# A decoder block on one core: a new order of calls in the attention and FFN stage

## The chip, the cores and the metric

One NeuronCore of a Trainium2 chip runs the whole kernel. The metric is the device time of one execution in microseconds, the median of the runs shown. The engines are TensorE (matrix products and transposes into PSUM), VectorE, ScalarE, GpSimd (which works on SBUF only in this kernel) and SyncE, which issues most transfers. Each engine works through its own list of instructions in order; semaphores tie the lists together.

## The reference

The input x is 4 x 256 tokens of 256 features. Three sublayers follow each other, each added to x and layer-normalised (a Mamba layer with a mixture of experts, cross attention to 4 x 64 context tokens with 16 heads of 128, and a feed-forward network whose activations and weights are rounded to fp8):

```python
x = _layernorm(x + _L0_attn_ref(x, ...))       # Mamba, router, 8 experts of 704, two per token
x = _layernorm(x + _L0_xattn_ref(x, ctx, ...))
x = _layernorm(x + _L0_ffn_ref(x, ...))

def _L0_xattn_ref(...):
    q = rmsnorm((hidden_states @ Wq).reshape(B, Sq, H, D), gq)
    k = rmsnorm((encoder_hidden_states @ Wk).reshape(B, Skv, H, D), gk)
    scores = jnp.einsum('bqhd,bkhd->bhqk', q, k) * scale
    attn = jax.nn.softmax(scores, axis=-1)
    return jnp.einsum('bhqk,bkhd->bqhd', attn, v).reshape(B, Sq, H * D) @ Wo

def _L0_ffn_ref(...):
    g = _qlinear(qx, sx, sc, w_gate, ...)      # fp8 rows times fp8 weights, both with scales
    u = _qlinear(qx, sx, sc, w_up, ...)
    t = jax.nn.silu(g) * u                     # then rounded to fp8 with a scale per row
    return _qlinear(qt, st, sct, w_down, ...)
```

## The kernel before

The 1024 tokens are 8 tiles of 128. After the Mamba layer and the experts (until about 444 us) comes the stage that the diff touches. First TensorE multiplies the query weights with the keys (`query_keys`, 16 products, each into one of six PSUM banks named by `QK_BANKS`; ScalarE copies each out in `take_qk`), so that the scores of a tile come straight from x. VectorE adds the experts' results to x and normalises it; TensorE transposes x in four quarters (`transpose_result`, banks `X1_BANKS`), and ScalarE copies them (`take_result`).

Then each tile t goes through the same calls, and each of the four compute engines has a list of these calls, written out for all 8 tiles, that sets the order:

- TensorE: `queries_of(t, g)` makes the four groups of queries, which are needed only for their mean squares; `scores_of`; `transpose_probs`; `values_of`; `transpose_tokens`; `gate_of_tokens`, `up_of_tokens`; `transpose_hidden`; `down`. `keep_busy(n)` makes n products that nobody reads.
- ScalarE: `mean_squares` of each query group, `exponential`, the copies of the transposed tiles (`take_transposed_probs`, `take_tokens`, `take_hidden`), `scale_tokens`, `silu_of`, `scale_hidden`, and `normalise_early`, the last layer norm of tiles 0 to 3.
- VectorE: `add_epsilon`, `take_scores` (subtracts the maximum while it reads PSUM), `scale_scores` (times the reciprocal root of the mean squares), `softmax`, `add_attention` (with the variance), `scale_of_tokens`, `round_tokens`, `take_gate`, `take_up` (both read PSUM), `scale_of_hidden`, `round_hidden`, `add_result`; for the end `variances`, `shift_of_output`, `normalise_output`. The products of gate and up of tiles 6 and 7 are VectorE's too.
- GpSimd: `query_rstd` and `tile_rstd` (powers of -0.5 of the query squares and of the variance), `rstd` for the output, and `product` (gate times up, both in SBUF) of tiles 0 to 5.

A call waits for its inputs and for its buffers. PSUM is shared: banks 0 and 1 take the query groups in turn, 2 and 3 scores or gates, 4 and 5 transposed probabilities or ups, 6 the values and the results of down, 7 the transposed tokens and hidden tiles. `bank_free` (L2234) makes a call wait until the earlier users of its bank, in the order of TensorE's list, have been read. SyncE stores the output in three parts, tiles 0 to 3 after `normalise_early`, then tiles 4 to 6 and tile 7, in this order.

## Time and profile before

| | us |
|---|---|
| runs shown, median (lowest to highest) | 630.56 (630.09 to 634.25) |
| profiled execution, its own time | 634.27 |
| its span, first to last instruction | 632.5 |

| busy in the span | us | share |
|---|---|---|
| TensorE, products | 588.6 | 93% |
| VectorE | 467.8 | 74% |
| ScalarE | 387.0 | 61% |
| GpSimd | 301.6 | 48% |

The shares are means over stages with different limits; the stage that is changed lies between 444 us and the end. In the order of time of an engine, the number in front of a row is its start in us from the start of the span and the next its length; then come engine, line, operation, tiles and shapes, and how many instructions are merged. Successive instructions of one engine overlap a little, so the length of a call is best read as the difference of two starts. An idle time in square brackets lies ahead of the row and names what ended it.

### The profile page before, as it was taken

Reading aid. Unit: us, or ns where it says so; the run is one execution under the profiler, and the core shown is the slowest. Engines: PE = TensorE matmul, PEld = TensorE weight load, DVE = VectorE, ACT = ScalarE, POOL = GpSimd, SP = SyncE. Lnnn points to the kernel's source line nnn. Section 1 sums busy time; section 2 is a strip of 40 time slices with the busy share of each in tenths; the row PEclk is TensorE's granted clock in tenths of the full one; section 3 lists DMA queues with packets and bytes.
Section 4 is the critical chain, followed back from the end, with each engine's and each line's share of the span. In section 5 each row is a group of like instructions: output and inputs, shape, how many; then the busy total and the mean of one; then the engine's idle time right before and its main releaser. Section 6 shows DMA issues by size and latency. Waiting matters only on the chain.

```text
span 632.5 us, 11059 instructions
## 1 busy us (share of the span) xinstructions
PE 588.6 (93%) x3696; PEld 445.2 (70%) x3696; DVE 467.8 (74%) x786; ACT 387.0 (61%) x881; POOL 301.6 (48%) x244
## 2 busy tenths in 40 slices
PE   6999779989899999999999999999999999999873
PEld 3653579988898888597788778779854655555631
DVE  5979999999999985544544552563536699899996
ACT  4579899999999956623222222231555577758642
POOL 7023589999999993123333333353222231515110
PEclk9999799999999999999999999999999999999988
DMA  8001561211211108244432432351410000000100
GB/s 286 1 2 36 142 243 52 67 51 57 61 51 58 43 2 308 91 188 171 171 107 98 171 112 92 123 183 62 151 59 0 1 2 0 2 0 2 34 1 33
DMA packets 18434, 52.43 MB, mean 83 GB/s; under 512 B 3873, under 2 KB 9648, under 8 KB 16721
## 3 DMA queue, kind: packets, MB, share of 16 engines
q1 hardware_dynamic: 15344, 42.36, 19.2%
q0 software_dynamic: 2752, 7.34, 3.9%
q10 hardware_dynamic: 288, 2.10, 0.9%
q8 instruction: 27, 0.44, 0.3%
q14 instruction: 23, 0.18, 0.1%
HBM read 47.13 MB, written 4.67 MB: 82 GB/s over the span
## 4 chain that ended last, share of the span: by engine, by line
PE 63%; DVE 16%; ACT 13%; issue 5%; DMA 2%; POOL 0%; DVEq 0%; POOLq 0%; ACTq 0%
PE ps L2189 11%; ACT arena L703 7%; PE ps L2267 6%; PE ps L2197 6%; ACT arena L718 3%; PE ps L1972 3%; PE ps L1957 3%; PE ps L2251 3%; PE ps L1806 3%; PE ps L2217 2%; PE ps L2006 2%; PE ps L2129 2%; PE ps L1815 2%; PE ps L1959 2%; DVE arena L1320 2%
## 5 line engine op out<-in xcount | busy, mean ns | idle before, releaser
L473 POOL TENSOR_TENSOR arena<-arena 128x1024 f32<-128x1024 f32 x63 | 147.3, 2378 | 4.1 <-DVE arena L1320 3.8
L1320 DVE TENSOR_TENSOR_SCAN arena<-arena,ps 128x1024 f32<-128x1024 f32 x64 | 143.4, 2279 | 4.8 <-ACT arena L703 1.3
L703 ACT ACTIVATE arena<-arena,a_neg 128x510 f32<-128x510 f32 x128 | 84.8, 713 | 1.9 <-DVE arena L1320 1.7
L2189 PEld LDWEIGHTS ps<-arena 128*128 128x128 f32 x660 | 75.5, 192 | 3.9 <-issue 3.1
L2189 PE MATMUL ps<-arena 128*128 128x128 f32 x660 | 77.4, 277 | 0.1
L1957 PE MATMUL ps<-ident,arena 128*128 128x128 f32 x384 | 65.0, 279 | 10.0 <-ACT arena L714 9.0
L1972 PE MATMUL ps<-ident,arena 128*128 128x128 f32 x512 | 67.3, 273 | 2.6 <-DVE arena L1329 1.8
L914 ACT ACTIVATE arena<-ps 128x256 f32<-128x256 f32 x45 | 17.3, 384 | 82.5 <-PE ps L2189 82.5
L718 ACT ACTIVATE arena<-arena,b_tok 128x512 f32<-128x512 f32 x96 | 65.0, 712 | 0.0
L1972 PEld LDWEIGHTS ps<-ident,arena 128*128 128x128 f32 x512 | 57.8, 141 | 4.0 <-DVE arena L1329 1.3
L2267 PE MATMUL ps<-arena 128*128 128x512 f32 x128 | 59.2, 596 | 1.6 <-ACT arena L942 1.2
L1957 PEld LDWEIGHTS ps<-ident,arena 128*128 128x128 f32 x384 | 46.0, 143 | 14.7 <-ACT arena L714 13.3
L1959 PE MATMUL ps<-arena 128*128 128x128 f32 x256 | 50.2, 278 | 0.0
L552 POOL TENSOR_TENSOR q_rs<-q_ms,neg_half 128x16 f32<-128x16 f32 x8 | 23.3, 2918 | 51.3 <-DVE q_ms L1562 51.3
L942 ACT ACTIVATE arena<-ps 128x128 f32<-128x128 f32 x128 | 33.5, 282 | 22.1 <-PE ps L2267 22.0
L2197 PE MATMUL ps<-arena 128*128 128x256 f32 x180 | 41.3, 379 | 0.0
L2267 PEld LDWEIGHTS ps<-arena 128*128 128x128 f32 x128 | 23.1, 190 | 23.8 <-issue 21.0
L523 POOL DMA_INDIRECT moe_out<-arena,result_now x23 | 24.1, 1047 | 32.8 <-DVE arena L1507 20.9
L1959 PEld LDWEIGHTS ps<-arena 128*128 128x128 f32 x256 | 39.4, 194 | 0.0
L1499 DVE TENSOR_TENSOR arena<-arena,ps 128x256 f32<-128x256 f32 x30 | 12.6, 421 | 35.1 <-ACT arena L914 34.2
L2197 PEld LDWEIGHTS ps<-arena 128*128 128x128 f32 x180 | 33.0, 190 | 3.9
L490 POOL DMA_INDIRECT arena<-hn_rows,row_now x23 | 25.4, 1106 | 18.2 <-POOL row_now L508 18.2
(315 smaller groups left out, 1150.5 us busy)
## 6 DMA issues: line engine op xcount, KB each, us to landing
arena<-in_w_moe SPq DMA_DIRECT2D x8, 2176.0 KB, 9.0
arena<-c_dram SPq DMA_DIRECT2D x32, 256.0 KB, 3.2
arena<-in_w_o ACTq DMA_DIRECT2D x1, 2048.0 KB, 12.8
arena<-in_w_qT SPq DMA_DIRECT2D x1, 2048.0 KB, 9.9
arena<-in_w_q SPq DMA_DIRECT2D x1, 2048.0 KB, 8.0
arena<-moe_out SPq DMA_DIRECT2D x8, 256.0 KB, 4.6
x<-in_x SPq DMA_DIRECT2D x2, 512.0 KB, 4.6
...
```

Of the source, the lines that this page charges most:

```text
L473: pool.tensor_tensor(in_chunks(hC[unit % 3]), in_chunks(h[unit % 3]), c_bc[:, m % C_BUFS, :].unsqueeze(1).to_broadcast([P, 2, HALF]), ALU. ...
L490: pool.indirect_dma_start(row_in, None, hn_rows[:, :], bass.IndirectOffsetOnAxis(index, 0)).then_inc(s["ld_rows"], 16)
L703: ins = nc.scalar.activation(dA_b[:, unit % 2, 2 * k:2 * k + 2, 1:], dt_b[:, c, 2 * half:2 * half + 2, 1:], ACT.Exp, scale=a_neg[:, c, n:n ...
L718: nc.scalar.activation(sdtx[m % 2][:, i, :], dtxT[:, HALF_TILES * half + i, :], ACT.Identity, scale=b_tok[:, HALF_TILES * half + i, n:n + ...
L942: ins = nc.scalar.activation(q_junk[:, g % 2, hd * DH:(hd + 1) * DH], ps[:, g % 2, hd * DH:(hd + 1) * DH], ACT.Square, scale=float(DH) ** ...
L1320: nc.vector.tensor_tensor_scan(h[unit % 3], dA[:, k, :], ps[:, 2 * k:2 * k + 2, :].rearrange("p a b -> p (a b)"), 0.0, ALU.mult, ALU.add). ...
L1957: ins = nc.tensor.transpose(dst, sdtx[m % 2][:, i, c * P:(c + 1) * P], ident[:, :])
L1959: ins = nc.tensor.matmul(dst, dtxT[:, HALF_TILES * half + i, c * P:(c + 1) * P], b_diag[m % 2], start=True, stop=True)
L1972: return nc.tensor.matmul(ps[:, bank, c * P:(c + 1) * P], part, ident[:, :], start=first, stop=last, is_transpose=ADD_TRANSPOSED, skip_gro ...
L2189: ins = nc.tensor.matmul(ps[:, bank, c * P:(c + 1) * P], w13[:, k, chunk * P:(chunk + 1) * P], xT[:, k, :], start=(k == 0), stop=(k == KD ...
L2197: ins = nc.tensor.matmul(ps[:, 6, 0:D], hid[:, c, :], w2[:, c, :], start=(c == 0), stop=(c == FCH - 1))
L2267: ins = nc.tensor.matmul(ps[:, g % 2, :], tokens(t, k), w_q[:, k, g * HALF:(g + 1) * HALF], start=(k == 0), stop=(k == KD - 1))
```

## The change

All calls stay, with their work; what changes is mostly their order in the four lists.

- `QK_BANKS`: the second eight query-key products take banks 5, 6, 7 in turn instead of 7, 5, 6.
- `X1_BANKS` and `transpose_result`: quarters 1, 2 and 3 of x all go to bank 4 (before: 1, 4, 4), and each waits for the copy of the quarter before it. The first query group no longer waits for the copy of the second quarter.
- `q_junk`: the squares of tile 0 are written to another place.
- `take_up(0)` now also waits for the scales' load, as `take_gate(0)` does, since it now runs first.
- GpSimd: the products stand later against the powers; the output's `rstd` moves behind `tile_rstd(5)`.
- ScalarE: `normalise_early` moves to the end of the list.
- TensorE, VectorE, ScalarE: the calls of the tiles interleave in another way. `scores_of(7)` and `transpose_probs(5)` come ahead of the last two query groups, gate, up and down of earlier tiles behind them; the 13 fillers are 1, 8, 2, 1, 1 instead of 2, 4, 4, 2, 1.

The diff, with its indentation shortened and a part of ScalarE's list left out:

```diff
--- before.py
+++ after.py
@@ -170,7 +170,7 @@
 kT = view(147, [HEADS, KVT])
 w_qT, w_q = view(0, [HEADS, D]), view(163, [KD, HEADS * DH])
 qk = [view(40.5, [BATCH, HEADS, KV]), view(123, [BATCH, HEADS, KV])]
-x1T, q_junk = view(179, [KD, T]), view(157, [2, HALF])
+x1T, q_junk = view(179, [KD, T]), [view(139, [2, HALF])] + [view(157, [2, HALF])] * (TILES - 1)
 shift, soft, pT = view(16.5, [2, HEADS, KV]), view(24.5, [2, HEADS, KV]), view(0, [2, PAIRS, P])
 gqk = sb("gqk", [P, 1])
 k_ms = sb("k_ms", [P, 2 * HEADS])
@@ -262,8 +262,8 @@
 SCALES_READY_AT, ROWS_LANDED_AT = 3, 8
 QUARTERS = range(4)
 pair_of = lambda q: slice(2 * q, 2 * q + 2)
-QK_BANKS = [2 + (QK_AT + n) % 6 for n in range(PAIRS)] + [5 + n % 3 for n in range(PAIRS, 2 * PAIRS)]
-X1_BANKS = (0, 1, 4, 4)
+QK_BANKS = [2 + (QK_AT + n) % 6 for n in range(PAIRS)] + [5 + (n + 1) % 3 for n in range(PAIRS, 2 * PAIRS)]
+X1_BANKS = (0, 4, 4, 4)
 CONV_TURNS = (((0, 0),), ((1, 0),), ((2, 0), (3, 0)), ((0, 1), (1, 1)), ((2, 1), (3, 1)))
 
 def tap_added(c, half, k):
@@ -567,21 +567,21 @@
 tile_rstd(0)
 query_rstd(2)
 tile_rstd(1)
+query_rstd(3)
 product(0)
-query_rstd(3)
-product(1)
 tile_rstd(2)
 query_rstd(4)
-product(2)
+product(1)
 tile_rstd(3)
 query_rstd(5)
+product(2)
 tile_rstd(4)
 product(3)
 query_rstd(6)
-rstd("eps5", "rstd_out", 1, OUT_PARTS[0])
 query_rstd(7)
 product(4)
 tile_rstd(5)
+rstd("eps5", "rstd_out", 1, OUT_PARTS[0])
 tile_rstd(6)
 tile_rstd(7)
 product(5)
@@ -939,7 +939,7 @@
         if g == 0 and t >= 2:
             act.wait_ge(s["q_rstd"], t - 1)
         for hd in range(4):
-            ins = nc.scalar.activation(q_junk[:, g % 2, hd * DH:(hd + 1) * DH], ps[:, g % 2, hd * DH:(hd + 1) * DH], ACT.Square,
+            ins = nc.scalar.activation(q_junk[t][:, g % 2, hd * DH:(hd + 1) * DH], ps[:, g % 2, hd * DH:(hd + 1) * DH], ACT.Square,
                                        scale=float(DH) ** -0.5, accum_out=q_ms[:, t % 2, 4 * g + hd:4 * g + hd + 1])
         ins.then_inc(s["q_squared"], 1)
 
@@ -995,9 +995,8 @@
 take_result(0)
 take_result(1)
 take_result(2)
-mean_squares(0, 0, 1, 2)
+mean_squares(0, 0, 1, 2, 3)
 take_result(3)
-mean_squares(0, 3)
 mean_squares(1, 0, 1)
 exponential(0)
 mean_squares(1, 2, 3)
@@ -1006,85 +1005,83 @@
 mean_squares(2, 0)
 exponential(1)
 mean_squares(2, 1, 2)
+scale_tokens(0)
 take_transposed_probs(1, 0)
 take_transposed_probs(1, 1)
-scale_tokens(0)
 mean_squares(2, 3)
 take_tokens(0)
-mean_squares(3, 0)
 exponential(2)
-silu_of(0)
-mean_squares(3, 1, 2)
+mean_squares(3, 0, 1, 2)
 scale_tokens(1)
-scale_hidden(0)
-take_tokens(1)
 mean_squares(3, 3)
 take_transposed_probs(2, 0)
 take_transposed_probs(2, 1)
 mean_squares(4, 0)
+silu_of(0)
+exponential(3)
+mean_squares(4, 1)
+scale_hidden(0)
+mean_squares(4, 2, 3)
+take_tokens(1)
+scale_tokens(2)
+take_transposed_probs(3, 0)
+take_hidden(0)
+take_transposed_probs(3, 1)
+mean_squares(5, 0)
+exponential(4)
+take_tokens(2)
+mean_squares(5, 1)
 silu_of(1)
-take_hidden(0)
-exponential(3)
...
 scale_tokens(3)
 take_transposed_probs(4, 1)
-mean_squares(6, 1)
+mean_squares(5, 3)
+silu_of(2)
 take_tokens(3)
+mean_squares(6, 0)
+take_hidden(1)
+scale_hidden(2)
+scale_tokens(4)
+mean_squares(6, 1, 2)
+silu_of(3)
+exponential(5)
+mean_squares(6, 3)
 take_hidden(2)
-silu_of(3)
-mean_squares(6, 2)
-scale_tokens(4)
-exponential(5)
 scale_hidden(3)
-mean_squares(6, 3)
 mean_squares(7, 0)
 take_tokens(4)
 mean_squares(7, 1)
-take_hidden(3)
-mean_squares(7, 2)
 exponential(6)
-mean_squares(7, 3)
 take_transposed_probs(5, 0)
 take_transposed_probs(5, 1)
-silu_of(4)
-normalise_early()
+take_hidden(3)
+mean_squares(7, 2, 3)
 take_transposed_probs(6, 0)
 take_transposed_probs(6, 1)
+silu_of(4)
 exponential(7)
 scale_hidden(4)
+take_transposed_probs(7, 0)
+take_transposed_probs(7, 1)
 scale_tokens(5)
-take_transposed_probs(7, 0)
+scale_tokens(6)
 take_tokens(5)
-take_transposed_probs(7, 1)
+take_hidden(4)
+take_tokens(6)
 silu_of(5)
-take_hidden(4)
-scale_tokens(6)
+silu_of(6)
+scale_hidden(5)
 scale_tokens(7)
-take_tokens(6)
-scale_hidden(5)
 take_tokens(7)
-silu_of(6)
-take_hidden(5)
 scale_hidden(6)
 silu_of(7)
+take_hidden(5)
 take_hidden(6)
 scale_hidden(7)
 take_hidden(7)
+normalise_early()
 
 @block.vector
 def _(dve):
@@ -1605,6 +1602,8 @@
 
 def take_up(t):
     dve.wait_ge(s["ff_psum"], 2 * t + 2)
+    if t == 0:
+        dve.wait_ge(s["ld_idx"], 112)
     if t >= 2:
         dve.wait_ge(s["prod_done"], t - 1)
     nc.vector.scalar_tensor_tensor(in_two(up_s[:, t % 2, :]), ps[:, 4:6, 0:FF // 2], xscale[:, t:t + 1], in_two(scale_rows[1]),
@@ -1674,92 +1673,92 @@
 scale_of_tokens(0)
 round_tokens(0)
 add_epsilon(2)
+take_scores(3)
+scale_scores(2)
 add_attention(1)
-scale_scores(2)
-take_gate(0)
-take_up(0)
 softmax(2)
 scale_of_tokens(1)
-scale_of_hidden(0)
+take_up(0)
+take_gate(0)
 round_tokens(1)
-take_scores(3)
-round_hidden(0)
 add_epsilon(3)
-take_gate(1)
-take_up(1)
 scale_scores(3)
 add_attention(2)
+scale_of_hidden(0)
+softmax(3)
+round_hidden(0)
+add_epsilon(4)
+scale_of_tokens(2)
+take_scores(4)
+scale_scores(4)
+round_tokens(2)
+add_result(0)
+take_gate(1)
+softmax(4)
+take_up(1)
+add_attention(3)
+take_gate(2)
 scale_of_hidden(1)
-scale_of_tokens(2)
-add_result(0)
-round_tokens(2)
+scale_of_tokens(3)
 round_hidden(1)
-softmax(3)
-take_scores(4)
-add_epsilon(4)
-add_result(1)
-take_gate(2)
-scale_scores(4)
+round_tokens(3)
+add_epsilon(5)
+take_scores(5)
 take_up(2)
-softmax(4)
-add_attention(3)
-scale_of_hidden(2)
-add_epsilon(5)
-scale_of_tokens(3)
-round_hidden(2)
-round_tokens(3)
-take_scores(5)
 scale_scores(5)
 add_attention(4)
+scale_of_hidden(2)
+scale_of_tokens(4)
 take_gate(3)
 take_up(3)
-scale_of_tokens(4)
-add_result(2)
+round_hidden(2)
 round_tokens(4)
+add_result(1)
+take_scores(6)
 scale_of_hidden(3)
-take_scores(6)
-round_hidden(3)
 add_epsilon(6)
 softmax(5)
+add_result(2)
+scale_scores(6)
+round_hidden(3)
+softmax(6)
+take_scores(7)
+add_epsilon(7)
+add_result(3)
 take_gate(4)
-scale_scores(6)
 take_up(4)
-add_result(3)
+scale_scores(7)
 variances("bn5", "eps5", OUT_PARTS[0])
-add_epsilon(7)
-softmax(6)
-shift_of_output()
-take_scores(7)
-scale_scores(7)
 add_attention(5)
 scale_of_hidden(4)
+softmax(7)
+add_attention(6)
 scale_of_tokens(5)
-softmax(7)
+scale_of_tokens(6)
 round_tokens(5)
-add_attention(6)
 round_hidden(4)
+round_tokens(6)
 take_gate(5)
-scale_of_tokens(6)
+take_up(5)
 add_attention(7)
-take_up(5)
-scale_of_tokens(7)
-add_result(4)
-round_tokens(6)
-scale_of_hidden(5)
-round_tokens(7)
 take_gate(6)
 take_up(6)
-round_hidden(5)
+add_result(4)
+scale_of_hidden(5)
+scale_of_tokens(7)
 product(6)
 scale_of_hidden(6)
+round_tokens(7)
+round_hidden(5)
+take_gate(7)
 take_up(7)
-take_gate(7)
 round_hidden(6)
 product(7)
 scale_of_hidden(7)
 add_result(5)
 round_hidden(7)
 add_result(6)
+shift_of_output()
 variances("bn5", "eps5", OUT_PARTS[1])
 add_result(7)
 variances("bn5", "eps5", OUT_PARTS[2])
@@ -2220,9 +2219,8 @@
 
 def transpose_result(q):
     pe.wait_ge(s["x_normed"], 2 * q + 2)
-    if q >= 2:
+    if q:
         pe.wait_ge(s["kv_out"], QK_AT + QK_BANKS.index(X1_BANKS[q]) + 1)
-    if q > 2:
         pe.wait_ge(s["x1T_done"], q)
     for k in range(KD):
         for i in range(2):
@@ -2257,7 +2255,6 @@
 
     for g in groups:
         if 4 * t + g == 0:
-            pe.wait_ge(s["x1T_done"], 2)
             pe.wait_ge(s["ld_o"], 32)
         if g == 0:
             pe.wait_ge(s["x1T_done"], t // 2 + 1)
@@ -2340,97 +2337,94 @@
 transpose_result(0)
 transpose_result(1)
 transpose_result(2)
-queries_of(0, 0, 1, 2)
+queries_of(0, 0, 1, 2, 3)
 transpose_result(3)
-queries_of(0, 3)
 scores_of(0)
 queries_of(1, 0, 1)
 scores_of(1)
 queries_of(1, 2, 3)
 scores_of(2)
 transpose_probs(0)
-queries_of(2, 0, 1)
+queries_of(2, 0)
 values_of(0)
-queries_of(2, 2)
+queries_of(2, 1, 2, 3)
 transpose_probs(1)
-queries_of(2, 3)
+scores_of(3)
 values_of(1)
 transpose_tokens(0)
-queries_of(3, 0)
+queries_of(3, 0, 1)
 gate_of_tokens(0)
 up_of_tokens(0)
-queries_of(3, 1, 2)
-scores_of(3)
-queries_of(3, 3)
-transpose_tokens(1)
+queries_of(3, 2, 3)
 transpose_probs(2)
 queries_of(4, 0)
+values_of(2)
+queries_of(4, 1, 2)
+transpose_tokens(1)
+queries_of(4, 3)
+scores_of(4)
+transpose_hidden(0)
+transpose_probs(3)
+queries_of(5, 0)
+down(0)
 gate_of_tokens(1)
 up_of_tokens(1)
-values_of(2)
-transpose_hidden(0)
-queries_of(4, 1, 2)
-down(0)
-scores_of(4)
+queries_of(5, 1)
 transpose_tokens(2)
-queries_of(4, 3)
-transpose_hidden(1)
-queries_of(5, 0)
-down(1)
-transpose_probs(3)
-queries_of(5, 1)
+values_of(3)
 gate_of_tokens(2)
 queries_of(5, 2)
+transpose_probs(4)
+queries_of(5, 3)
+scores_of(5)
 up_of_tokens(2)
-values_of(3)
-queries_of(5, 3)
-transpose_probs(4)
-queries_of(6, 0, 1)
-scores_of(5)
+values_of(4)
 transpose_tokens(3)
-values_of(4)
+queries_of(6, 0)
 gate_of_tokens(3)
 up_of_tokens(3)
-transpose_hidden(2)
-queries_of(6, 2)
-down(2)
+transpose_hidden(1)
+queries_of(6, 1, 2)
+down(1)
 scores_of(6)
 queries_of(6, 3)
+transpose_hidden(2)
 queries_of(7, 0)
+down(2)
+queries_of(7, 1)
 transpose_tokens(4)
-queries_of(7, 1)
+scores_of(7)
+transpose_probs(5)
+queries_of(7, 2)
 transpose_hidden(3)
+queries_of(7, 3)
+down(3)
+transpose_probs(6)
 gate_of_tokens(4)
 up_of_tokens(4)
-queries_of(7, 2)
-down(3)
-queries_of(7, 3)
-transpose_probs(5)
-scores_of(7)
 values_of(5)
-transpose_probs(6)
 values_of(6)
 pe.wait_ge(s["q_squared"], 4 * TILES)
-keep_busy(2)
+keep_busy(1)
 transpose_probs(7)
+values_of(7)
 transpose_tokens(5)
 gate_of_tokens(5)
-values_of(7)
 transpose_hidden(4)
 up_of_tokens(5)
-down(4)
-keep_busy(4)
 transpose_tokens(6)
 gate_of_tokens(6)
 up_of_tokens(6)
+down(4)
+keep_busy(8)
 transpose_tokens(7)
 gate_of_tokens(7)
 up_of_tokens(7)
 transpose_hidden(5)
+keep_busy(2)
 down(5)
-keep_busy(4)
 transpose_hidden(6)
-keep_busy(2)
+keep_busy(1)
 down(6)
 keep_busy(1)
 transpose_hidden(7)
```

## Rows read from the trace of the kernel before

**Rows 1.** Busy us (xinstructions) by stretch: TensorE, its loads, VectorE, ScalarE, GpSimd; clock, DMA.

```profile
463.00:578.00 115.00, 112.64 (x407) 62.04 (x408) 88.82 (x149) 72.82 (x304) 32.51 (x18) 1.00 0.00 1
...
600.00:628.00 28.00, 18.82 (x84) 9.12 (x84) 26.54 (x57) 12.09 (x21) 3.77 (x4) 0.94 0.00 1
628.00:632.50 4.50, 0.00 (x0) 0.00 (x0) 0.00 (x0) 0.00 (x0) 0.00 (x0) 0.51 0.34 117
```

**Rows 2.** Order of time, TensorE, head of the stage (columns as told above).

```profile
454.26 7.38 PE L2217 MATMUL ps<-arena 128*128 128x128 f32 x64 [0.87 <-ACT arena L925]
461.48 1.47 PE L2229 MATMUL ps<-ident,x 128*128 128x128 f32 x12
463.31 5.42 PE L2267 MATMUL ps<-arena 128*128 128x512 f32 x12 [0.35 <-ACT arena L930]
```

**Rows 3.** Order of time, TensorE, around the last query group.

```profile
572.34 0.50 PE L2322 MATMUL ps<-ident,arena 128*128 128x128 bf16 x6
572.67 1.36 PE L2304 MATMUL ps<-arena 128*128 128x352 bf16 x8
573.87 1.88 PE L2267 MATMUL ps<-arena 128*128 128x512 f32 x4
...
576.24 1.88 PE L2267 MATMUL ps<-arena 128*128 128x512 f32 x4
577.96 1.04 PE L2280 MATMUL ps<-ident,arena 128*128 128x128 f32 x8
578.83 3.60 PE L2251 MATMUL ps<-arena 128*128 128x512 f32 x8
582.27 3.62 PE L2289 MATMUL ps<-arena 128*128 128x256 f32 x16
```

**Rows 4.** Order of time, VectorE, 566 to 585 us.

```profile
566.43 0.88 DVE L1623 TENSOR_REDUCE tmax<-arena 128x1 f32<-128x704 f32 x1
...
567.61 1.20 DVE L1552 TENSOR_REDUCE top<-ps 128x16 f32<-128x1024 f32 x1
...
569.99 0.88 DVE L1633 SCALAR_TENSOR_TENSOR arena<-arena 128x704 f32<-128x704 f32 x1
...
574.48 0.89 DVE L1604 TENSOR_TENSOR arena<-ps,arena 128x704 f32<-128x704 f32 x1
575.27 1.22 DVE L1558 TENSOR_TENSOR arena<-arena,q_rs 128x1024 f32<-128x1024 f32 x1
576.41 0.95 DVE L1610 SCALAR_TENSOR_TENSOR arena<-ps,xscale,arena 128x704 f32<-128x704 f32 x1
577.27 0.49 DVE L1642 SCALAR_TENSOR_TENSOR ps<-ps,tscale,arena 128x256 f32<-128x256 f32 x1
...
579.33 0.17 DVE L1562 TENSOR_SCALAR q_ms<-q_ms 128x16 f32<-128x16 f32 x1
...
584.99 1.22 DVE L1558 TENSOR_TENSOR arena<-arena,q_rs 128x1024 f32<-128x1024 f32 x1
```

**Rows 5.** Order of time, GpSimd, 522 to 603 us.

```profile
522.61 1.67 POOL L563 TENSOR_TENSOR arena<-arena 128x704 f32<-128x704 f32 x1
...
579.37 1.01 POOL L541 TENSOR_TENSOR rs<-ms,neg_half 128x4 f32<-128x4 f32 x1 [4.50 <-DVE ms L1519]
580.35 2.90 POOL L552 TENSOR_TENSOR q_rs<-q_ms,neg_half 128x16 f32<-128x16 f32 x1
...
601.22 1.72 POOL L563 TENSOR_TENSOR arena<-arena 128x704 f32<-128x704 f32 x1 [0.40 <-issue]
```

**Rows 6.** Order of time, VectorE, passes beside and without a product of GpSimd.

```profile
522.74 2.62 DVE L1558 TENSOR_TENSOR arena<-arena,q_rs 128x1024 f32<-128x1024 f32 x1 [1.44 <-POOL q_rs L552]
...
597.74 0.42 DVE L1585 TENSOR_TENSOR arena<-x,up_mask 128x256 f32<-128x256 f32 x1
...
601.44 1.78 DVE L1585 TENSOR_TENSOR arena<-x,up_mask 128x256 f32<-128x256 f32 x1
```

**Rows 7.** Order of time, ScalarE, the early normalising.

```profile
582.38 2.06 ACT L991 ACTIVATE x<-x,ms,rs 128x256 f32<-128x256 f32 x4
```

17 lines of the change are left out of this document (2 added, 15 removed).

## The prediction

> **What bounds the kernel now.** I looked first at the busy time by stretch of the last stage, which is all that the diff touches [rows 1]. The reader is to see two different bounds there. From 463 to 578 us TensorE is busy 112.64 of 115 us while VectorE is busy 88.82: TensorE bounds this part, and it stands still for only 2.36 us of it, of which 0.31 lie before its first query product at 463.31. From 600 to 628 us VectorE is busy 26.54 of 28 us and TensorE, filler products included, only 18.82: VectorE bounds the end. Whatever a new order does in the first part is hidden unless it makes TensorE wait less or more; in the second part it must take work or waits away from VectorE.
>
> The second view was TensorE's order of time at the head of the stage [rows 2] and around its last query group [rows 3]. Differences of two start times give the length of a call: six transposes of a hidden tile 0.33 us (572.34 to 572.67), gate and up of one tile 1.20, one query group 1.72 (576.24 to 577.96), down 0.65 (573.87 to 576.24, less a query group), transposed probabilities 0.87, scores 3.44. The last query group of tile 7 ends at 577.96.
>
> The third view was VectorE's order of time [rows 4], read the same way: scale_of_hidden 1.18, take_scores 2.38, round_hidden with a softmax 4.49 (569.99 to 574.48, a 0.08 us add_epsilon between them), take_gate 0.79, scale_scores 1.14, take_up 0.86, add_result with the variances of four tiles behind it 2.06 (577.27 to 579.33), of which I give those variances, five tiny passes, 0.6 and add_result 1.44. It leads to the point where the two bounds meet. The squares of the last query group let add_epsilon(7) go at 579.33; GpSimd first does the reciprocal root of the output (1.01 us) and then that of the queries (2.90 us) [rows 5]; scale_scores(7) starts at 584.99. From there to the end VectorE works through its queue almost without a pause. So the end is the start of scale_scores(7), plus what VectorE has left, plus the stores.
>
> **The change part by part.** First the head. The query-key products stop for 0.87 us between their two halves, since both sides of that seam use bank 7 [rows 2]. With the new turn of the banks product 8 meets a bank that was read three products earlier; copies keep pace with products, so the stop goes: -0.87, and the products end at 460.77 instead of 461.64. But x is now transposed through bank 4 three times in a row, and each time but the first waits for the copy of the one before. Four transposes are 0.49 us (1.47 for twelve). A copy with its two hand-overs is shown by no row alone: TensorE stood 0.35 us for one that was well under way, which is the bound below, and 0.87 us at the seam for one that began about when TensorE came to it, which is the nearest row; half as much again, 1.3, is my bound above. So 460.77 + 3 x 0.49 + 2 x 0.87 = 463.98, against 463.31: +0.67 for all that follows (bounds: -0.4 and +1.5).
>
> Second, what TensorE does before the last query group. The new order puts scores(7) and transpose_probs(5) in front of it (3.44 + 0.87) and gate, up (1.20) and down(3) (0.65) behind it: +2.46. Against this stands TensorE's waiting. Going through the new lists call by call with the lengths above, I find every bank and every input there in time, but for some 0.2 us before down(2), whose input is copied behind the squares of the group just before it. So of the 2.36 - 0.31 = 2.05 us of waits nothing but 0.2 stays. The last query group then ends at 577.96 + 0.67 + 2.46 - 2.05 + 0.2 = 579.2.
>
> Third, scale_scores(7). From the end of that group to add_epsilon(7) it takes 1.37 us now (577.96 to 579.33), giving 580.6. The root of the output stands behind tile_rstd(5) on GpSimd, so its 1.01 us leave this path, and 2.90 us with two hand-overs bring scale_scores(7) to 583.6: 1.4 earlier than 584.99, though the query group is 1.2 later. Is VectorE there? scores(6) ends 14.5 us before the last query group does (five query groups 8.6, scores 3.44, transposed probabilities 0.87, two hidden tiles transposed 0.66, one tile of tokens, two transposes instead of six, 0.1, down 0.65 and its wait): 564.7. From then VectorE has take_scores(6), scale_of_hidden(3), softmax(5), add_result(2), scale_scores(6), round_hidden(3), softmax(6), take_scores(7): 2.38 + 1.18 + 2.7 + 1.44 + 1.14 + 1.8 + 2.7 + 2.38 = 15.7, so it comes to add_epsilon(7) at 580.4 if it never waits, and is through add_result(3), take_gate(4) and take_up(4) (3.09) at 583.6 or 583.7. Three queues meet within 0.2 us; there is no slack in any.
>
> Fourth, what VectorE has left. The calls behind scale_scores(7) are those of before, with the variances of the first four tiles (0.6) and shift_of_output (0.15) added, which ran ahead of it: +0.75. One pass that a product of GpSimd held up goes: the 128x256 product at 601.44 took 1.78 us where the same pass took 0.42 at 597.74 [rows 5, 6]: a product of GpSimd had begun at 601.22. That is -1.36. product(5) now runs beside take_gate, take_up and add_result, which read PSUM. New is a wait of add_attention(5): values(5) ends at about 579.2 + 0.65 + 0.87 + 1.20 + 3.6 = 585.5 (the pass of values at 582.27 is 3.62 long), and VectorE would be free at 585.3: +0.2, or +0.7 where up(4) waits for the copy of the probabilities; I take +0.5. Sum -0.1.
>
> Fifth, the end. normalise_early (four ScalarE passes, 2.06 us [rows 7]) goes behind take_hidden(7), where ScalarE has nothing else; it runs beside VectorE's last add_result and normalising, so at nothing, and it would cost its 2.06 us only if it were later than these. But SyncE stores the parts in turn, and now the first 512 KB go out with the last 512 KB. After 628 us the transfers took 0.34 of 4.5 us, 1.5 us for the 0.53 MB of the last two parts [rows 1]. The first part is issued about 1.2 us ahead of the others, so of its 1.5 us some 0.3 remain (bounds 0 and 1.5).
>
> The rest I cost at nothing: the other scratch tile for the squares of tile 0 is the same work; the wait that take_up(0) gains is the one that take_gate(0) already carries, and both now run later. The number of filler products is 13 in both. The first part's delayed passes (scale_scores(3) took 2.62 us instead of 1.22 beside a product [rows 5, 6]) go too, but there TensorE covers them.
>
> Sum against the profiled execution (span 632.5, its own time 634.27): -1.4 - 0.1 + 0.3 = -1.2. The median of the runs shown is 630.56, 3.7 below that execution, and I move the difference to it: **629.4 us**.
>
> **The rivals.** *The collision moves to the worst place.* query_rstd(7) releases scale_scores(7) and lets product(4) start on GpSimd at the same moment; before, at 522.61 and 522.74, just this pair cost scale_scores 1.4 us (2.62 against 1.22) [rows 5, 6]. For it: silu(4) is ready within 0.2 us of that moment by my count. Against it: by that count VectorE is first. Price +1.4: 630.8. The Trainium skill (SBUF — State Buffer, Who interferes with whom) says that the pass that starts first holds the port shared by VectorE and GpSimd for its whole length and the other stands; by it the time would be 629.4 with VectorE first and 630.8 with GpSimd first. The trace agrees, 1.67 us of product and 1.40 us of delay.
>
> *VectorE comes late, slower than before.* Place: the queue from take_scores(6) to add_epsilon(7). It has no slack, and softmax(5), softmax(6) and round_hidden(3) wait in it for ScalarE, whose calls are queued behind squares of later query groups. In the first part VectorE now idles 26.2 of 115 us [rows 1], 23%; that share on 15.7 us of work is 4.7 us. Then scale_scores(7) starts at 588.3, 3.3 later than before, and the end is 4.7 above the forecast: 634.1. From 1.2 us of such waiting on, the kernel is no longer faster. Against it: in the old order much of the idling was for scores that TensorE had not yet made, and here they lie ready.
>
> *More than I count.* With the short hand-overs at the head (-1.0 against my sum), no wait for values(5) (-0.5), VectorE's pauses of the old end gone (28 - 26.54: -1.5) and the store hidden (-0.3): 626.1. Against it: VectorE's own 15.7 us queue holds scale_scores(7) at 583.6 even if TensorE is early, so the first term hardly counts.
>
> **How the numbers follow.** Forecast 0.45 (628 to 630.5), collision 0.15 (630 to 631.5), late VectorE 0.25 (630.6 to 638), more 0.15 (623.5 to 628). The forecast is the likeliest of them. One per cent, about what a measurement of this kernel can tell from no change (its three runs lie 0.7% apart), is 6.3 us. To be over 1% faster is beyond the sum of all gains and has 0.04; to be over 1% slower needs 7.5 us of waiting in a queue that should have none, a third or so of that rival: 0.09; the rest, 0.87, is within 1%. The range leaves out a tenth at either side: 625.5 to 635.0; the forecast's own is 628 to 630.5.
>
> **What would show it.** Right: the first query group starts near 464.0; TensorE's waits from there to the last query group are under 0.5 us; that group ends near 579.2 and scale_scores(7) starts near 583.6 with a length of 1.2; no VectorE pass behind it is longer than its kind; the last stores move about 1 MB. Wrong: scale_scores(7) at 2.6 us (the collision), idle time of VectorE between take_scores(6) and take_scores(7) (the late queue), TensorE standing for a bank or a transposed tile in the middle tiles, which my walk through the lists would have missed, or a gap between VectorE's last pass and the last stores.

## The result and the profile after

| | before | after |
|---|---|---|
| median of 20 runs each, us | 631.00 | 629.05 |
| lowest to highest | 629.48 to 635.32 | 627.74 to 632.08 |
| ratio of the times, 95% interval | | 0.9963 [0.9951, 0.9976] |
| profiled execution, its own time | 634.27 | 629.13 |
| its span | 632.5 | 627.4 |

The kernel is 0.37% faster: inside the 1% that the forecast counted as no change, but resolved by so many runs. Forecast: 629.4. That the two medians lie only 0.35 us apart is in part luck: the forecast stood on a median of 630.56 from three runs of before; from the 631.00 of twenty its -1.2 would have given 629.8.

The spans differ by 5.1 us, and most of that is not the change. The first query-key product, where the changed stage begins, starts at 446.08 us before and at 442.81 after, with nothing changed ahead of it. So all that follows is counted **from the start of that product**, "stage time"; a stretch of after is 3.27 us earlier in span time than its like of before. The stage, to the end of the span, took 186.42 us before and 184.59 after: -1.83, near the -1.95 of the medians. The first query-key products and VectorE's last pass in before:

```profile
446.08 7.31 PE L2217 MATMUL ps<-arena 128*128 128x128 f32 x64
...
626.47 1.37 DVE L1524 TENSOR_SCALAR x<-x,mv,rs 128x256 f32<-128x256 f32 x4
```

| stage time, us | before | after | forecast moved it by | measured |
|---|---|---|---|---|
| first query group starts | 17.23 | 17.59 | +0.67 | +0.36 |
| last query group ends | 131.88 | 132.17 | +1.2 | +0.29 |
| scale_scores(7) starts | 138.91 | 136.82 | -1.4 | -2.09 |
| VectorE's last pass ends | 181.76 | 179.88 | -1.5 | -1.88 |
| end of the span | 186.42 | 184.59 | -1.2 | -1.83 |

Busy time by stretch of after, the first row the like of the first of [rows 1], the second the end behind VectorE's last passes:

```profile
459.73:574.73 115.00, 114.80 (x412) 63.54 (x413) 86.07 (x149) 73.00 (x303) 31.42 (x18) 1.00 0.00 1
624.73:627.40 2.67, 0.00 (x0) 0.00 (x0) 0.00 (x0) 0.00 (x0) 0.00 (x0) 0.50 0.21 70
```

TensorE's standing in this stretch went from 2.36 us to 0.20, all of it ahead of the first query group. Its head and its last query group in order of time, answering to [rows 2, 3]:

```profile
442.81 14.46 PE L2216 MATMUL ps<-arena 128*128 128x128 f32 x128
457.10 0.60 PE L2227 MATMUL ps<-ident,x 128*128 128x128 f32 x4
458.53 0.63 PE L2227 MATMUL ps<-ident,x 128*128 128x128 f32 x4 [0.83 <-ACT arena L930]
459.93 0.63 PE L2227 MATMUL ps<-ident,x 128*128 128x128 f32 x4 [0.78 <-ACT arena L930]
460.40 4.89 PE L2264 MATMUL ps<-arena 128*128 128x512 f32 x11
...
573.20 1.94 PE L2264 MATMUL ps<-arena 128*128 128x512 f32 x4
574.98 0.82 PE L2327 MATMUL ps<-arena 128*128 128x256 bf16 x6
```

The 128 query-key products run without a stop; instead there are two stops of 0.8 us, for the copies of quarters 0 and 1. VectorE and GpSimd around scale_scores(7), answering to [rows 4, 5]:

```profile
576.37 0.17 DVE L1559 TENSOR_SCALAR q_ms<-q_ms 128x16 f32<-128x16 f32 x1
...
578.57 0.94 DVE L1609 SCALAR_TENSOR_TENSOR arena<-ps,xscale,arena 128x704 f32<-128x704 f32 x1
579.63 1.23 DVE L1555 TENSOR_TENSOR arena<-arena,q_rs 128x1024 f32<-128x1024 f32 x1
580.77 0.38 DVE L1514 BATCH_NORM_AGGREGATE mv<-bn 128x2 f32<-128x6 f32 x4
581.18 1.24 DVE L1516 TENSOR_SCALAR ms<-mv 128x4 f32<-128x4 f32 x1
582.34 0.41 DVE L1572 TENSOR_TENSOR x<-x,ps 128x256 f32<-128x256 f32 x1
```

```profile
576.63 2.90 POOL L552 TENSOR_TENSOR q_rs<-q_ms,neg_half 128x16 f32<-128x16 f32 x1 [9.31 <-DVE q_ms L1559]
579.68 2.71 POOL L563 TENSOR_TENSOR arena<-arena 128x704 f32<-128x704 f32 x1 [0.16 <-ACT arena L969]
...
599.01 1.68 POOL L563 TENSOR_TENSOR arena<-arena 128x704 f32<-128x704 f32 x1 [0.34 <-ACT arena L969]
```

The queues meet as forecast: the root of the queries ends at 579.53, VectorE's take_up(4) at 579.51. scale_scores(7) takes its normal 1.23 us (1.22 or 1.23 also in the seven kernels below that keep this order), and product(4), which starts 0.05 us after it, is the one held up (2.71 us against 1.68). But two rows further on in VectorE's list a pass over 128x4 elements, the last of the variances, takes 1.24 us.

### The profile page after: what moved, and what is told of

It is laid out like the page before. It is cut to its first block, busy times and chain, and to the rows that moved or that the text cites. A ratio compares the mean times of both kernels' runs of the same rounds, so it can differ in the third digit from the quotient of the medians.

```text
span 627.4 us, 11061 instructions
## 1 busy us (share of the span) xinstructions
PE 583.9 (93%) x3696; PEld 443.2 (71%) x3696; DVE 463.2 (74%) x786; ACT 387.4 (62%) x881; POOL 300.1 (48%) x244
## 4 chain that ended last, share of the span: by engine, by line
PE 69%; ACT 13%; DVE 11%; issue 4%; DMA 2%; DVEq 0%; POOLq 0%; ACTq 0%
PE ps L2188 11%; PE ps L2264 9%; ACT arena L703 7%; PE ps L2196 6%; PE ps L2249 4%; ACT arena L718 3%; PE ps L1971 3%; PE ps L2286 3%; PE ps L1956 3%; PE ps L2128 3%; PE ps L2216 2%; PE ps L2005 2%; PE ps L1805 2%; PE ps L1814 2%; PE ps L1958 2%
```

## The experiments

Ratios are against runs of the kernel before on the same chip; where none is given, the kernel ran once, with its profile. The tables' stage times are those of each kernel's own profile, one each. How far they can be trusted shows where the lists are the same: from the first query group to the end of the last one, after and its variants except e3_scores7 take 114.56 to 114.58 us, and from scale_scores(7) to the last pass before and e5_banks, which share that part, take 42.85 and 42.75. So a tenth of a microsecond in the tail says nothing.

**The head (e1_head, e5_banks).** Two edits stand in the head: the turn of the query-key banks, and x transposed through bank 4 three times. e1_head is after with the old `X1_BANKS` and their waits; e5_banks is before with nothing but the new turn.

```diff
--- e1_head against after
-X1_BANKS = (0, 4, 4, 4)
+X1_BANKS = (0, 1, 4, 4)
...
-    if q:
+    if q >= 2:
         pe.wait_ge(s["kv_out"], QK_AT + QK_BANKS.index(X1_BANKS[q]) + 1)
+    if q > 2:
         pe.wait_ge(s["x1T_done"], q)
...
+    if 4 * t + g == 1:
+        pe.wait_ge(s["x1T_done"], 2)
--- e5_banks against before
-... [5 + n % 3 for n in range(PAIRS, 2 * PAIRS)]
+... [5 + (n + 1) % 3 for n in range(PAIRS, 2 * PAIRS)]
```

> The changed kernel, but the quarters of x go to banks 0, 1, 4, 4 as in the kernel before (the new turn of the query-key banks stays), and only the second query group waits for the copy of the second quarter. Theory (TensorE carries the stage from its head to the last query group, and the other queues follow it): the two stops of TensorE between the transposes in the changed kernel, 0.83 and 0.78 us, go, the first query group starts 1.5 to 1.8 us earlier counted from the first query-key product, and the end comes as much earlier: 627.3 against 629.05, ratio to the kernel before 0.9935 to 0.994. Rival (VectorE's queue holds scale_scores(7) by itself): the first query group is as much earlier, scale_scores(7) and the end by less than 0.5, ratio 0.9955 to 0.9965.

> The kernel before, with nothing but the new turn of the query-key banks (5, 6, 7). Theory (TensorE carries the stage): the stop of 0.87 us between the halves goes and the end comes 0.7 to 1.1 us earlier, ratio 0.998 to 0.999. Rival (the gain at the head is lost later, in TensorE's waits or VectorE's queue): the first query group starts 0.9 earlier, the end does not move, ratio 0.9995 to 1.0005.

| | first query group | last query group ends | stage ends | ratio [95%] |
|---|---|---|---|---|
| before | 17.23 | 131.88 | 186.42 | |
| e5_banks | 16.12 | 130.78 | 185.20 | 0.9985 [0.9958, 1.0011] |
| after | 17.59 | 132.17 | 184.59 | 0.9963 [0.9951, 0.9976] |
| e1_head | 15.89 | 130.46 | 182.79 | 0.9945 [0.9921, 0.9968] |

TensorE at the head of e1_head, in order of time:

```profile
443.51 14.46 PE L2216 MATMUL ps<-arena 128*128 128x128 f32 x128
457.80 1.76 PE L2228 MATMUL ps<-ident,x 128*128 128x128 f32 x12
459.40 6.17 PE L2267 MATMUL ps<-arena 128*128 128x512 f32 x14
```

The new turn alone is worth 1.11 us at the first query group; bank 4 for quarters 1 to 3, with its waits, costs 1.70, more than that. What the head wins or loses arrives at the end unchanged: 1.70 becomes 1.80, 1.11 becomes 1.22. TensorE carries the stage rigidly down to its last query group, as the theory had it; the rival of e1_head fell (scale_scores(7) comes at 135.10, 1.72 earlier than in after). So the changed kernel holds two opposite edits, and the one in `X1_BANKS` costs about as much as the whole change gained. The intervals of the runs of e1_head and after overlap, and that of e5_banks holds 1; that e1_head is better than after, and e5_banks better than before, rests on the stage times.

**The held-up pass behind scale_scores(7) (e2_var).** The variances of tiles 0 to 3 go behind add_attention(5), out of the way of product(4).

```diff
 scale_scores(7)
-variances("bn5", "eps5", OUT_PARTS[0])
 add_attention(5)
+variances("bn5", "eps5", OUT_PARTS[0])
```

> The changed kernel, with the variances of tiles 0 to 3 behind add_attention(5) on VectorE. Theory (the pass of 128x4 in these variances, 1.24 us where its kind takes 0.17, stands for product(4) of GpSimd, and it held up add_attention(5) by 0.6 us, the rest being hidden by the wait for values(5)): the pass takes 0.2 us, values(6) starts 0.6 earlier, and the end comes 0.4 to 0.7 earlier, ratio 0.995 to 0.9955. Rival (the time is VectorE's standing for values(5), or the pass is slow for another reason): the pass stays long or the end does not move, ratio 0.996 to 0.9965.

Measured: ratio 0.9968 [0.9943, 0.9993], stage 184.40, only 0.19 below after (0.4 to 0.7 was expected). VectorE in order of time:

```profile
582.22 1.23 DVE L1555 TENSOR_TENSOR arena<-arena,q_rs 128x1024 f32<-128x1024 f32 x1
584.33 0.42 DVE L1572 TENSOR_TENSOR x<-x,ps 128x256 f32<-128x256 f32 x1 [0.88 <-PE ps L2286]
...
585.93 0.17 DVE L1516 TENSOR_SCALAR ms<-mv 128x4 f32<-128x4 f32 x1
```

The pass takes 0.17 instead of 1.24, as expected, yet most of the gain did not come. VectorE now stands 0.88 us for values(5). In stage time add_attention(5) starts at 138.93 instead of 139.53, 0.60 earlier, but the variances, which had filled part of that wait, now come behind it and take 0.48 (585.53 to 586.01). So of the 1.07 of hold-up 0.47 had lain over a wait that was there anyway, and most of the other 0.60 went to the new place of the variances.

**The place of scores(7) (e3_scores7).** scores(7) goes behind the last query group on TensorE, and VectorE's add_epsilon(7), take_scores(7), scale_scores(7) follow each other, ahead of add_result(3), take_gate(4), take_up(4).

```diff
--- TensorE, then VectorE
 transpose_tokens(4)
-scores_of(7)
 transpose_probs(5)
...
 queries_of(7, 3)
+scores_of(7)
...
-take_scores(7)
 add_epsilon(7)
+take_scores(7)
+scale_scores(7)
 add_result(3)
 take_gate(4)
 take_up(4)
-scale_scores(7)
```

> The changed kernel, with the scores of tile 7 made behind the last query group again, as in the kernel before, and taken behind add_epsilon(7); scale_scores(7) then follows at once, add_result(3), take_gate(4) and take_up(4) behind it. Theory (the gain of the new order is that scores(7) lie ready, so VectorE does not stand for them): the last query group ends 3.4 us earlier, but VectorE stands 1 to 1.4 us before take_scores(7), and the end is 0.8 to 1.4 later than in the changed kernel: ratio 0.9975 to 0.9985. Rival (the last query group alone sets scale_scores(7)): the end is as early as or earlier than in the changed kernel, ratio 0.996 or less.

Measured: ratio 1.0001 [0.9977, 1.0024]: all of the gain is gone. Stage 188.28, 3.7 above after, of which 0.57 is a later first query group (VectorE's normalised x came later in this execution). Its waits (us in total, times, longest), VectorE's from 560 to 585 us and TensorE's longest from 463 to 600:

```profile
DVE top L1549 <- PE ps L2249: 2.7, 2, 2.1
DVE q_ms L1559 <- ACT arena L942: 1.0, 1, 1.0
...
PE ps L2319 <- DVE arena L1637: 1.7, 2, 1.4
```

The last query group ends only 1.6 us earlier with the head taken off, not the expected 3.4, since TensorE stood 1.7 us for round_hidden (L1637). scale_scores(7) itself is no later than in after once the head is taken off (137.33 - 0.57 = 136.76), but VectorE has stood 2.1 + 1.0 us to get there, and the 3.09 us of add_result(3), take_gate(4) and take_up(4) are now behind it: from scale_scores(7) to the last pass 46.30 us instead of 43.06. The direction was expected, the size not: the early scores(7) is worth some 3 us, because it lets VectorE do other work while the last query group and its root are made. The root is not what scale_scores(7) waits for here: it ends at 579.05 (576.15 and 2.90), and scale_scores(7) starts at 580.65, behind take_scores(7).

**The late store (e4_early), and with the head (e7_head_early).** normalise_early goes back ahead, behind silu_of(6), with shift_of_output behind scale_of_tokens(6).

```diff
 silu_of(6)
+normalise_early()
 scale_hidden(5)
...
-normalise_early()
...
 scale_of_tokens(6)
+shift_of_output()
 round_tokens(5)
...
-shift_of_output()
```

> The changed kernel, with the early normalising moved back from the end of ScalarE's list to behind silu_of(6), and shift_of_output on VectorE to behind scale_of_tokens(6), so that the first 512 KB of the output are stored long before the last. Theory (the late store costs nothing, since 1.5 us of transfers begin ahead of the others): the time from VectorE's last pass to the end stays at 4.6 to 4.7 us and the stage as it is, 184.5 us from the first query-key product. Rival (the last stores stand behind the first, as the forecast's term of 0.3 us and its bound of 1.5 have it): that time falls to 4.4 or less, the stage by 0.3 or more.

> The changed kernel with the quarters of x in banks 0, 1, 4, 4 (1.8 us earlier in the stage in the run with this alone) and the early normalising moved back from the end of ScalarE's list. Theory (the first is worth 1.8 us, the second nothing): 182.7 us from the first query-key product to the end, ratio to the kernel before 0.993 to 0.9945. Rival (the store is worth something too): 182.4 or less, ratio 0.9925 or less.

From VectorE's last pass to the end of the span: 4.66 us before, 4.71 after, 4.72 in e4_early, whose first part was stored long ago (its stage: 184.77, of which 0.13 is a later head). The stores and the last pass of after, SyncE's queue and VectorE in order of time:

```profile
621.29 2.06 SPq L369 DMA_DIRECT2D out<-x  x3
```
```profile
621.32 1.37 DVE L1521 TENSOR_SCALAR x<-x,mv,rs 128x256 f32<-128x256 f32 x4
```

So 512 KB more in the last store cost nothing that can be seen. e7_head_early ends its stage at 182.81, as e1_head does and as expected, and has the lowest median: 627.61 us, ratio 0.9948 [0.9928, 0.9968]. By its stage it beats both kernels; against the kernel before the runs say so too, against after their intervals overlap.

**One held-up pass of the first part (e6_swap, e13_swap_fill).** In before, add_attention(2) is put ahead of scale_scores(3), so that product(1) falls beside add_attention's wait for TensorE. e13_swap_fill has two more fillers behind down(4).

```diff
--- e6_swap against before; e13_swap_fill has both
-scale_scores(3)
 add_attention(2)
+scale_scores(3)
...
 down(4)
-keep_busy(4)
+keep_busy(6)
```

> The kernel before, with add_attention(2), which reads PSUM, ahead of scale_scores(3) on VectorE, so that product(1) of GpSimd no longer meets scale_scores(3). Theory (in TensorE's part of the stage a held-up VectorE pass is hidden): scale_scores(3) takes 1.2 to 1.4 us instead of 2.62, VectorE is about 1 us ahead there, and the stage ends as before, 186.2 to 186.6 us from the first query-key product when its head takes as long. Rival (these collisions are what the new order takes away and earns): the stage ends 0.7 to 1.4 us earlier.

> The kernel before with add_attention(2) ahead of scale_scores(3), which brought scale_scores(7) 0.72 us forward but the end 1.19 back, now with 6 fillers behind down(4) instead of 4. Theory (the pass that product(1) held up cost 0.7 us, through the rounded tokens that TensorE waited for; the late end of that run was TensorE's half clock): scale_scores(7) stays 0.7 earlier than in the kernel before, the granted clock stays at 1.00 through 606 to 618 us, and the stage ends at 185.5 to 185.9, with a head as long as in the kernel before. Rival (the swap itself disturbs the tail): 186.4 or later with the clock at 1.00.

| | scale_scores(3) takes | last query group ends | scale_scores(7) starts | stage ends |
|---|---|---|---|---|
| before | 2.62 | 131.88 | 138.91 | 186.42 |
| e6_swap | 1.22 | 131.17 | 138.19 | 187.61 |
| e13_swap_fill | 1.22 | 131.15 | 138.18 | 185.60 |

The pass falls to its normal length, and scale_scores(7) starts 0.7 us earlier. TensorE had not covered the held-up pass; it had waited for what came behind it, the rounded tokens of tile 2 (L1593). Their transposes, first in before, then in e6_swap:

```profile
531.49 0.28 PE L2297 MATMUL ps<-ident,arena 128*128 128x128 bf16 x2 [0.54 <-DVE arena L1593]
```
```profile
529.80 0.28 PE L2297 MATMUL ps<-ident,arena 128*128 128x128 bf16 x2
```

In stage time that is 85.41 and 84.71: 0.70 earlier, the whole of what reaches scale_scores(7). But e6_swap's end is 1.19 later. Busy time by stretch and TensorE's order of time in e6_swap, and VectorE's only wait from 584 us on (us in total, times, longest):

```profile
610.00:612.00 2.00, 0.95 (x8) 0.63 (x8) 1.90 (x5) 0.90 (x2) 0.00 (x0) 0.52 0.00 0
612.00:614.00 2.00, 2.00 (x8) 1.24 (x6) 1.90 (x3) 1.97 (x3) 0.00 (x0) 0.50 0.00 0
```
```profile
611.66 1.44 PE L2330 MATMUL ps<-arena 128*128 128x256 bf16 x6 [1.05 <-ACT arena L985]
612.89 5.59 PE L2336 MATMUL ps<-arena 128*128 128x512 f32 x8
618.32 0.50 PE L2322 MATMUL ps<-ident,arena 128*128 128x128 bf16 x6
```
```profile
DVE arena L1633 <- ACT arena L978: 2.1, 1, 2.1
```

TensorE's granted clock, 1.00 up to 610 us (2.4 GHz), is at its half level (1.2 GHz) from 610 to 616, behind a stretch from 602.7 us on in which it stood five times (1.73, 0.48, 0.94, 0.88 and 1.05 us). The fillers in its list then take 5.59 us instead of 3.60, and the transposes of the hidden tile 6 stand behind them; ScalarE copies these before it scales hidden tile 7, and VectorE waits 2.1 us for that. In e13_swap_fill, with two fillers more in the place of the stop of 1.73, the same stretch reads:

```profile
610.00:612.00 2.00, 1.14 (x8) 0.87 (x9) 1.92 (x4) 1.40 (x2) 0.00 (x0) 1.00 0.00 0
...
611.52 3.60 PE L2336 MATMUL ps<-arena 128*128 128x512 f32 x8
```

The clock stays at 1.00, VectorE does not wait, and the 0.73 us won at scale_scores(7) arrive as 0.82 at the end (0.72 as 0.72 against e10_fill below, which has the same fillers). Each of the two ran once, and that the fillers are what kept the clock is not shown: e5_banks has the same five stops as e6_swap, and its clock stays at 1.00 through them:

```profile
602.32 0.29 PE L2297 MATMUL ps<-ident,arena 128*128 128x128 bf16 x2 [1.73 <-DVE arena L1593]
```
```profile
608.00:610.00 2.00, 0.95 (x12) 0.74 (x10) 1.90 (x5) 1.06 (x2) 0.00 (x0) 1.00 0.00 0
```

**Two fillers more alone (e10_fill).** In before, `keep_busy(6)` for `keep_busy(4)` behind down(4), as above.

> The kernel before, with 6 fillers behind down(4) instead of 4, which fills the 1.74 us in which TensorE stands before the transposed tokens of tile 6. Theory of the clock: the granted clock stays at 1.00 through 606 to 618 us or falls later and shorter, the stage ends as in the profile of before or up to 0.5 earlier (there VectorE did not wait for TensorE), but the slow executions get rarer: median 0.5 to 1.5 us below the kernel before, ratio 0.9975 to 0.9995. Rival: the fillers only stand in the way of the transposed tokens, ratio 1.000 to 1.003.

Measured: 631.07 us (12 runs), ratio 1.0011 [0.9994, 1.0029], stage 186.32. Before itself has a dip in its tail:

```profile
608.00:610.00 2.00, 1.52 (x7) 0.74 (x6) 2.00 (x4) 1.91 (x4) 0.00 (x0) 0.50 0.03 8
```

With the fillers it is gone, and the end moves by 0.10, no more than between before and e5_banks, whose tail has the same list and no dip. So this dip, behind which VectorE did not come to wait for TensorE, cost nothing that can be told. The expected gain in the median did not come: the ratio lies where the rival had it, though the fillers held nothing up.

**Fewer fillers (e11_less).** After, with `keep_busy(4)` instead of `keep_busy(8)` behind down(4).

> The changed kernel, with 4 fillers behind down(4) instead of 8, as many as the kernel before has there. Theory (the fillers keep TensorE at its upper clock through the tail, and the tail's waits grow when it falls): between the last filler and the transposed tokens of tile 7 TensorE stands some 4 us instead of 1.12, its granted clock falls to 0.5 for some us behind that, VectorE waits for gate(7), up(7) or a hidden tile, and the stage ends 0.5 to 3 us later than 184.6; ratio to the kernel before 0.998 to 1.001. Rival (VectorE's queue covers TensorE's clock in the tail): clock lower, stage 184.4 to 184.9, ratio 0.9955 to 0.997.

Measured: 630.20 us (12 runs), ratio 0.9989 [0.9970, 1.0008]; stage 185.29, 0.70 above after. TensorE from the fillers on, first of after, then of e11_less, and behind them the busy time of e11_less by stretch:

```profile
598.65 7.03 PE L2333 MATMUL ps<-arena 128*128 128x512 f32 x16
606.81 0.29 PE L2294 MATMUL ps<-ident,arena 128*128 128x128 bf16 x2 [1.12 <-DVE arena L1590]
607.57 1.37 PE L2301 MATMUL ps<-arena 128*128 128x352 bf16 x8 [0.48 <-ACT arena L965]
```
```profile
596.75 3.60 PE L2333 MATMUL ps<-arena 128*128 128x512 f32 x8
604.91 0.40 PE L2294 MATMUL ps<-ident,arena 128*128 128x128 bf16 x2 [4.56 <-DVE arena L1590]
605.78 2.53 PE L2301 MATMUL ps<-arena 128*128 128x352 bf16 x8 [0.48 <-ACT arena L965]
```

```profile
602.00:604.00 2.00, 0.00 (x0) 0.00 (x0) 1.90 (x5) 0.89 (x3) 0.00 (x0) 0.61 0.00 0
604.00:606.00 2.00, 0.61 (x3) 0.26 (x4) 1.93 (x5) 0.38 (x1) 0.00 (x0) 0.50 0.00 0
```

While TensorE stands for 4.56 us (600.35 to 604.91) the granted clock of e11_less falls, as its busy time by stretch shows, and it is 0.50 until 608 us; gate and up of tile 7 take 2.53 us instead of 1.37, and VectorE waits 0.6 and 0.3 us for them. In after the clock stays at 1.00 there and VectorE has neither wait. The four fillers that the change adds at this place, which I had costed at nothing, are worth 0.70 us in the stage; the runs point the same way (0.9989 against 0.9963), though their intervals overlap. The mean granted clock of the runs does too: a median of 0.986 in the twelve of e11_less, 0.989 in those of before on the same chip, 0.991 in the twenty of after.

**The old collision put back (e9_collide, e12_collide_fill).** In after, scale_of_tokens(7) goes ahead of add_result(4), where product(5) is running; e12_collide_fill has also 11 fillers instead of 8.

```diff
 take_up(6)
+scale_of_tokens(7)
 add_result(4)
 scale_of_hidden(5)
-scale_of_tokens(7)
...
-keep_busy(8)
+keep_busy(11)
```

> The changed kernel, with scale_of_tokens(7), whose passes work on SBUF, ahead of add_result(4) in VectorE's tail, so that it meets product(5) of GpSimd; the three calls hold the same work. Theory (a pass that a product holds up in VectorE's tail is paid in full at the end): one pass of scale_of_tokens(7) takes about 1 us longer than its 0.4, and the stage ends 0.8 to 1.1 us later, 185.4 to 185.7 us from the first query-key product. Rival (the tail has waits that swallow it): the pass is as long, the stage ends less than 0.3 later.

> The changed kernel with scale_of_tokens(7) ahead of add_result(4), so that it meets product(5), as in the run that ended 3.84 us later, now with 11 fillers behind down(4) instead of 8, which fill the 3.02 us in which TensorE stood in that run. Theory (of the 3.84 us the held-up pass and the wait for the buffer of product(6) are 0.8 and 1.05, the rest is TensorE at half clock): the granted clock stays at 1.00, VectorE no longer waits for gate(7), up(7) and down(7), and the stage ends 1.6 to 2.2 us later than 184.6, at 186.2 to 186.8. Rival (the order alone costs all): 188 or more.

VectorE and TensorE of e9_collide in order of time:

```profile
598.97 1.20 DVE L1581 TENSOR_SCALAR x<-x,mv,tile_rs 128x256 f32<-128x256 f32 x1
...
604.99 0.89 DVE L1617 TENSOR_TENSOR arena<-arena 128x704 f32<-128x704 f32 x1 [1.05 <-ACT arena L976]
```
```profile
608.03 0.39 PE L2294 MATMUL ps<-ident,arena 128*128 128x128 bf16 x2 [3.02 <-DVE arena L1590]
608.90 2.53 PE L2301 MATMUL ps<-arena 128*128 128x352 bf16 x8 [0.48 <-ACT arena L965]
```

The collision itself is there and small: L1581 takes 1.20 us instead of 0.40. But the stage ends at 188.43, 3.84 later, where 0.8 to 1.1 was expected. The new place also made product(6) wait 1.05 us for ScalarE, and by then TensorE had stood 3.02 us: its clock falls to 0.50, gate and up of tile 7 take twice as long, and VectorE waits for TensorE and ScalarE four times more (0.6, 0.3, 0.8, 0.6). e12_collide_fill, with the clock at 1.00 through the tail, ends at 186.69, and at 186.48 with its 0.21 us of later head taken off: about half of the 3.84 was TensorE at half clock; the 1.9 that are left are the collision's 0.8 and the 1.0 us wait of product(6). Each of the two ran once.

## Why the prediction was right, and where its steps were not

**Head: +0.67 forecast, +0.36 measured.** Right in kind. Without the seam the products end 1.11 us earlier, not 0.87: the stop that the row shows was not the whole price of a bank that is not free (the next paragraph says what a stop costs beside its idle time). The three transposes ahead of the first query group take 3.30 us from the first transpose to the first query (457.10 to 460.40), 3.21 by my sum; the stops were 0.83 and 0.78, near the 0.87 that I took from the nearest row. My reason for the first of them was not quite right: quarter 0 lies in bank 0, so quarter 1 does not meet it in bank 4 (and quarter 3 comes only behind the first query groups), and this stop is the wait for the copy of the quarter before that the new code puts ahead of quarter 1 too. How much of the 1.70 of e1_head is bank 4 and how much this wait, no run shows.

**TensorE up to the last query group: +0.6 of its own forecast, -0.1 measured.** From the first query group to the end of the last one it took 114.65 us before and 114.58 after. 2.46 us of work came in, and the waits of 2.05 went altogether; the 0.2 before down(2) was not there either. That leaves 0.5, and it lies in how I priced a stop: the lengths of calls as differences of starts, the waits as the idle times listed. Calls that follow each other overlap, and a stop costs that overlap too: the one of 0.54 us ahead of the transposed tokens of tile 2 was worth 0.70 when it went (531.49 in before, 529.80 in e6_swap). The 2.05 us are three stops; at 0.16 each, an estimate from this one, they make up the 0.5. That every input would be there in time was the riskiest claim, and it held.

**scale_scores(7): -1.4 forecast, -2.09 measured.** From the end of the last query group to scale_scores(7) it takes 4.65 us instead of 7.03; by my steps 4.4. The rest of the difference is the query group in front of it. The new path is the forecast one: the queries' root follows add_epsilon(7) at once, from 576.63 to 579.53. But the old path I had read wrongly. In before the queries' root ends at 583.25 (580.35 and 2.90 [rows 5]), 1.74 us ahead of scale_scores(7) at 584.99, so neither it nor the root of the output ahead of it set that start. What set it was scores(7), which TensorE made behind the last query group [rows 3] and VectorE took as soon as it was there:

```profile
582.47 1.23 DVE L1552 TENSOR_REDUCE top<-ps 128x16 f32<-128x1024 f32 x1 [0.22 <-PE ps L2251]
```

The 7.03 us are the transposed probabilities (0.87), scores(7) (3.44), the hand-over (0.20) and take_scores(7) (2.52). So what the new order earns here is that scores(7) is made and taken ahead of the last query group's root, as e3_scores7 shows; only then does the root become the path. My sum was not hurt, because it was added up along the new path and not from the old one. What the output's root alone is worth in its new place, no run shows.

A second argument failed with it. Against more gain I had held that VectorE's queue of 15.7 us keeps scale_scores(7) at 583.6 even if TensorE is early. The queue has that length (560.60 to 576.25), but it starts with take_scores(6), which stood for TensorE:

```profile
560.60 1.23 DVE L1549 TENSOR_REDUCE top<-ps 128x16 f32<-128x1024 f32 x1 [0.62 <-PE ps L2249]
```

So the whole queue moves with TensorE, and an early TensorE counts in full (e1_head: first query group 1.70 earlier, scale_scores(7) 1.72).

The rival of the late VectorE fell: between take_scores(6) and scale_scores(7) VectorE has no wait that the profile lists, and is free for add_epsilon(7) 0.1 us before that starts (575.02 and 1.23 of take_scores(7) end at 576.25). Its idle time of the first part is no smaller than before (28.9 of 115 us); the longest of it lies in front of the scores of earlier tiles (9.1 us in five waits for TensorE, 7.7 in four before), so the idling for scores that I had expected to go did so only for tile 7.

**The tail: -0.1 forecast, +0.21 measured,** a sum of terms of which one was missed. The collision at 601.44 [rows 6] is gone: product(5) at 599.01 runs beside take_up(6) and add_result(4), which read PSUM, and neither is longer than its kind. But product(4) found a victim that I had not looked at. I had asked who comes first, scale_scores(7) or product(4), and VectorE did, by 0.05 us. The tiny 128x4 pass behind it was then held up for the rest of the product: 1.07 us. My sign "no VectorE pass behind it is longer than its kind" failed. That the end hardly moved is the wait for values(5) that I had put at +0.5. In e2_var values(5) comes at 138.93, and without the hold-up VectorE would have been there 0.5 us earlier; so only about 0.6 of the 1.07 added to the path.

The Trainium skill (SBUF — State Buffer, Who interferes with whom) says that whichever pass starts first holds the shared port for its length while the other stands. The rows agree at both places: scale_scores(7) began 0.05 us ahead of product(4) and was not delayed, and L1516 behind it was.

**Store: +0.3 forecast, +0.05 measured,** within its bounds. e4_early puts it at 0.

**Costed at nothing, and wrong.** Two sentences failed without hurting the sum. "There TensorE covers them": of the held-up passes of the first part, before has three that are longer than their kind, by 1.37, 1.40 and 1.42 us, after none. One is scale_scores(3) [rows 6]; the others are

```profile
510.43 1.77 DVE L1584 TENSOR_SCALAR x<-x,mv,tile_rs 128x256 f32<-128x256 f32 x1
561.74 1.84 DVE L1585 TENSOR_TENSOR arena<-x,up_mask 128x256 f32<-128x256 f32 x1
```

Taking away one of them, scale_scores(3), moved scale_scores(7) by 0.7 us (e13_swap_fill); the other two were not tried alone. The gain was in my sum all the same, under another name, as waits of TensorE that go. And "fillers 13 in both": their place matters, 0.70 us (e11_less). The forecast's total assumed that TensorE's calls keep their length in the tail; with four fillers in the place of the eight they did not.

In sum: -1.2 forecast, -1.83 in the stage, -1.95 by the medians. The steps that came out shorter than forecast are the head (0.3), TensorE's list (0.7) and the store (0.25); longer were the way from the last query group to scale_scores(7) (0.25) and the tail (0.3). They cancel in part, and that the sum is no further off is luck to that extent.
